# A decoder layer with mixture of experts: the expert block list in two parts, the first placed before the end of attention

**Profile.** One profiled execution on the slowest core, in us unless ns is written; L12 is line 12 of the kernel. 1 busy time (PEld: TensorE's weight loads), 2 busy tenths in 40 slices (PEclk: granted clock), 3 DMA queues, 4 the chain that ended last, 5 costly groups with the idle time before them and its releaser, 6 DMA issues.

```text
span 1130.9 us, 40204 instructions
## 1 busy us (share of the span) xinstructions
PE 966.9 (85%) x11750; PEld 699.8 (62%) x11751; DVE 891.6 (79%) x2556; ACT 729.7 (65%) x2268; POOL 562.2 (50%) x1174
## 2 busy tenths in 40 slices
PE   4889999999999999999999999999997588888810
PEld 2567666666666676766676666666665356656610
DVE  2589999999999999999999999999886344544448
ACT  3677777777777777777777777777763144444400
POOL 1245455544455544555554555444543177777730
PEclk9999999999999999999999999999998599999965
DMA  5000000000000000000000000000010233333349
GB/s 174 11 16 21 21 18 21 21 18 23 19 18 23 18 19 23 18 21 21 18 21 21 18 22 20 18 23 18 14 48 20 69 105 102 104 105 102 104 155 320
DMA packets 69215, 55.15 MB, mean 49 GB/s; under 512 B 10433, under 2 KB 63425, under 8 KB 69185
## 3 DMA queue, kind: packets, MB, share of 16 engines
q1 hardware_dynamic: 50944, 31.58, 10.0%
q0 software_dynamic: 8704, 17.91, 4.8%
q10 hardware_dynamic: 9536, 5.30, 1.6%
HBM read 32.66 MB, written 24.20 MB: 50 GB/s over the span
## 4 chain that ended last, share of the span: by engine, by line
PE 46%; DVE 21%; issue 18%; DMA 3%; SPq 2%; DVEq 2%; ACT 1%; POOL 1%; POOLq 0%; ACTq 0%
DVE max_x L744 6%; PE PS L403 6%; PE PS L371 6%; PE PS L359 6%; PE PS L537 4%; PE PS L383 3%; PE PS L483 3%; DVE t_x L776 2%; PE PS L471 2%; PE PS L488 2%; PE PS L492 2%; PE PS L408 2%; PE PS L559 2%; DMA made_rows<-rows_out,rows_in 2%; DVE tn_x L781 2%
## 5 line engine op out<-in xcount | busy, mean ns | idle before, releaser
L962 POOL TENSOR_SCALAR var_ln<-mv_ln 128x1 f32<-128x1 f32 x192 | 36.6, 191 | 301.4 <-DVE mv_ln L736 296.8
L1012 POOL DMA_INDIRECT made_rows<-rows_out,rows_in x144 | 138.1, 959 | 65.1 <-issue 38.8
L998 POOL DMA_INDIRECT sent_rows<-rows_sent,row_i x128 | 130.9, 1023 | 61.2 <-issue 42.0
L751 DVE TENSOR_TENSOR z_x<-PS,max_x 128x960 f32<-128x960 f32 x128 | 148.0, 1157 | 2.4
L596 ACT ACTIVATE e_x<-PS 120x512 f32<-120x512 f32 x256 | 145.6, 635 | 6.0 <-PE PS L371 5.7
L371 PE MATMUL PS<-pack_first,z_x 128*120 128x128 f32 x1024 | 147.5, 277 | 2.4 <-DVE z_x L751 2.4
L744 DVE TENSOR_REDUCE max_x<-PS 128x8 f32<-128x960 f32 x128 | 147.2, 1150 | 2.7 <-PE PS L359 2.5
L359 PE MATMUL PS<-k_x,q_x 32*128 32x480 f32 x512 | 139.3, 620 | 1.9 <-ACT z_s L607 1.9
L371 PEld LDWEIGHTS PS<-pack_first,z_x 128*120 128x120 f32 x1024 | 115.0, 138 | 14.9 <-issue 12.3
L965 POOL TENSOR_TENSOR rstd_ln<-var_ln,minus_half 128x1 f32<-128x1 f32 x192 | 106.7, 556 | 29.8 <-POOL var_ln L962 29.0
L607 ACT ACTIVATE z_s<-PS,nmax_s 128x63 f32<-128x63 f32 x512 | 111.7, 329 | 13.8 <-DVE nmax_s L763 8.0
(11 more groups left out here) (145 smaller groups left out, 2249.0 us busy)
## 6 DMA issues: line engine op xcount, KB each, us to landing
rows_in<-sent_rows SPq DMA_DIRECT2D x144, 64.5 KB, 1.9
back<-made_rows SPq DMA_DIRECT2D x32, 256.0 KB, 5.9
X<-x SPq DMA_DIRECT2D x64, 64.0 KB, 1.8
out<-X ACTq DMA_DIRECT2D x32, 128.0 KB, 5.6
ctx_now<-ctx SPq DMA_DIRECT2D x64, 60.0 KB, 1.8
made_rows<-rows_out,rows_in POOLq DMA_INDIRECT x144, 2.3
w_up<-gate_up SPq DMA_DIRECT2D x1, 2048.0 KB, 7.8
sent_rows<-rows_sent,row_i POOLq DMA_INDIRECT x128
```

The source lines that it names most:

```text
L751: nc.vector.tensor_tensor(z_x[:, part, :].rearrange("p (b h) k -> p b h k", b=2), SC[1 - half][:, :, 0:4 * SK].rearrange("p b (h k) -> p b ...
L998: nc.gpsimd.indirect_dma_start(sent[:, :], bass.IndirectOffsetOnAxis(row_i[:, s:s + 1], 0), rows_sent[:, s, :], None).then_inc(S["f_sent"] ...
L1012: nc.gpsimd.indirect_dma_start(made[:, :], bass.IndirectOffsetOnAxis(rows_in[:, u, a, D:W].bitcast(U32), 0), rows_out[:, u, a, :], None).t ...
```

**Old kernel.**

- median of 3 runs: 1132.41 us (1131.51 to 1133.24)
- the profiled execution: 1132.77 us, span 1130.9 us
- PE busy: 966.9 us (85%)
- DVE busy: 891.6 us (79%)
- ACT busy: 729.7 us (65%)
- POOL busy: 562.2 us (50%)
- chain that ended last: PE 46%, DVE 21%, issue 18%, DMA 3%

**Task.**

```python
x = x + self_attention(layernorm(x))             # 8 heads, window 32, sink
x = x + cross_attention(layernorm(x), ctx)       # 16 heads of 8 channels
n = layernorm(x)
top_vals, top_idx = top_k(n @ router.T, 2)       # 16 experts
gates = sigmoid(top_vals)
# each (token, expert) pair: h = silu(gate) * up ; y = h @ down[expert]
x = x + sum_s gates[s] * expert[top_idx[s]](n) + shared_expert(n)
```

**Modification.** The block list is now made in two parts. The first covers 96 blocks that are certain from the counts known at step 62 (only whole blocks of each expert are counted): 15 links on DVE, placed at five points of each of the steps 62 and 63, two transposes on PE at the head of cross-attention in step 64, and a copy into `table`. SyncE waits for that table and for the rows sent up to the 58th tile, and then loads the first eight pairs. PE no longer waits for the whole table before its first pair. The second part (the other 48 blocks) is made in pieces by DVE during the pairs 1 to 9, transposed by PE at pair 11, copied at pair 13 and waited for at pair 15 (PE) and before pair 24 (SyncE). The 16 region fills all come from SyncE, one behind each load of the pairs 8 to 23; ScalarE issues none. The 16 transfers that fill the spare region are one. Of the links' functions the diff below shows some; those left out are of the same kind.

```diff
@@ -49,6 +49,8 @@
 W = D + 1
 TOKENS = TILES * P
 PLACES = ROWS // P
+FIRST = 96
+MAGIC = 1.5 * 2.0 ** 23
 assert ROWS % P == 0 and PLACES * PLACES <= 1 << 24
...
@@ -291,28 +291,28 @@
                 sp.wait_ge(S["x_T_ps"], t)
                 sp.dma_start(ctx_now[:], A["ctx"][t, :, :]).then_inc(S["ctx_in"], 16)
 
-            for b in range(SPARE):
-                sp.dma_start(sent[DUMMY + b * P:DUMMY + (b + 1) * P, :], A["c_fill"][(E + b) * P:(E + b + 1) * P, :].bitcast(F32)).then_inc(S["zeroed"], 16)
-            sp.wait_ge(S["zeroed"], 16 * SPARE)
-            sp.wait_ge(S["t_tail"], 1)
-            for e in range(0, E // 2, 2):
-                fill_tail(sp, e)
-            sp.wait_ge(S["f_sent"], 32 * TILES)
-            sp.wait_ge(S["t_table"], 1)
-
+            sp.dma_start(sent[DUMMY:ROWS, :], A["c_fill"][E * P:, :].bitcast(F32)).then_inc(S["zeroed"], 16)
             def load(j, u):
                 both = sp.value_load(entry(0, j), min_val=0, max_val=PLACES * PLACES - 1)
                 for a, r in enumerate((both % PLACES, both // PLACES)):
                     sp.dma_start(rows_in[:, u, a, :], sent[bass.ds(r * P, P), :]).then_inc(S[f"e_in{u}"], 16)
 
 
+            sp.wait_ge(S["t_table"], 1)
+            sp.wait_ge(S["f_sent"], 32 * (LOOP_TO - SKEW["ffn"]))
             for j in range(RING):
-                if j < E // 2:
-                    sp.wait_ge(S[f"tail{j}"], 32)
                 load(j, j)
-                if E // 2 + 2 * j < E:
-                    fill_tail(sp, E // 2 + 2 * j)
-            with sp.Fori(1, PAIRS // RING) as r:
+            sp.wait_ge(S["t_tail"], 1)
+            for r in range(1, 3):
+                for u in range(RING):
+                    sp.wait_ge(S[f"e_out{u}"], r * 32)
+                    load(r * RING + u, u)
+                    fill_tail(sp, (r - 1) * RING + u)
+            sp.wait_ge(S["f_sent"], 32 * TILES)
+            sp.wait_ge(S["t_filled"], 16 * E)
+            sp.wait_ge(S["t_table"], 2)
+            sp.wait_ge(S["zeroed"], 16)
+            with sp.Fori(3, PAIRS // RING) as r:
                 for u in range(RING):
                     sp.wait_ge(S[f"e_out{u}"], r * 32)
                     load(r * RING + u, u)
...
@@ -383,6 +383,10 @@
                             mm = pe.matmul(scores[b:b + WIN], q_s[64 * kv:64 * kv + 64, b:b + WIN],
                                            k_s[64 * kv:64 * kv + 64, :, b:b + 2 * WIN], start=False, stop=True, tile_position=(64 * kv, b))
                     mm.then_inc(S["s_sc"], 1)
+                if isinstance(i, int) and i == LOOP_TO + 2:
+                    pe.wait_ge(S["f_base"], b_f)
+                    rows_of(1, FIRST)
+                    pe.wait_ge(S["t_table"], 1)
                 if runs("cross", i):
                     wait(pe, "x_q", n_x)
                     wait(pe, "x_k", n_x)
@@ -493,15 +497,14 @@
                 if runs("cross", i):
                     cross_transposes(3)
 
+            def rows_of(part, blocks):
+
+                pe.wait_ge(S["t_offsets"], part)
+                for r in range(2):
+                    mm = pe.transpose(M3[0:1, 2 * P + r * PAIRS:2 * P + r * PAIRS + blocks // 2], entries[0:blocks // 2, r:r + 1], ident[0:blocks // 2, 0:blocks // 2])
+                mm.then_inc(S["t_rows"], 1)
+
             steps_of(pe, step)
-
-
-            pe.wait_ge(S["t_full"], 1)
-            pe.matmul(M3[:, 0:E], tri[:, 1, :], full[:], start=True, stop=True).then_inc(S["t_blocks"], 1)
-            pe.wait_ge(S["t_offsets"], 1)
-            for r in range(2):
-                mm = pe.transpose(M2[0:1, r * PAIRS:(r + 1) * PAIRS], entries[0:PAIRS, r:r + 1], ident[0:PAIRS, 0:PAIRS])
-            mm.then_inc(S["t_rows"], 1)
 
 
             XT, HT = PS[:, 0, :], PS[:, 1, :]
...
@@ -526,6 +529,10 @@
 
             def pair(j, u):
                 static = isinstance(j, int)
+                if static and j == 11:
+                    rows_of(2, BLOCKS - FIRST)
+                if static and j == 15:
+                    pe.wait_ge(S["t_table"], 2)
                 if static or u == 0:
                     expert_at.clear()
                 look_up(j, u, -1)
...
@@ -666,10 +673,6 @@
 
             XT, HT = PS[:, 0, :], PS[:, 1, :]
             GU = [PS[:, 5, :], PS[:, 6, :]]
-            act.wait_ge(S["t_tail"], 1)
-            for e in range(1, E, 2):
-                fill_tail(act, e)
-
             def pair(j, u):
                 static = isinstance(j, int)
                 if not static or 0 <= j - 1 < PAIRS:
...
@@ -735,6 +740,102 @@
+            def summed_up(sums, n):
+
+                for k, by in enumerate((1, 2, 4, 8)):
+                    dve.wait_ge(S["t_step"], n + k)
+                    nc.vector.tensor_tensor(sums[:, (k + 1) % 2, E:], sums[:, k % 2, E:], sums[:, k % 2, E - by:2 * E - by], ALU.add).then_inc(S["t_step"], 1)
+
+            def list_first(p):
+
+                if p == 0:
+                    dve.wait_ge(S["f_base"], LOOP_TO - SKEW["ffn"])
+                    nc.vector.tensor_tensor(count[:], base[:], base0, ALU.subtract).then_inc(S["t_step"], 1)
+                if p == 1:
+                    dve.wait_ge(S["t_step"], 1)
+                    nc.vector.tensor_scalar(blocks[:], count[:], 1.0 / P, (0.5 - P / 2) / P, ALU.mult, ALU.add).then_inc(S["t_step"], 1)
+                if p == 2:
+                    dve.wait_ge(S["t_step"], 2)
+                    nc.vector.tensor_scalar(ends[:, 0, E:], blocks[:], MAGIC, MAGIC, ALU.add, ALU.subtract).then_inc(S["t_step"], 1)
+                if p == 3:
+                    dve.wait_ge(S["t_step"], 3)
+                    nc.vector.tensor_scalar(weight[:], ends[:, 0, E:], -1.0, float(REGION // P), ALU.mult, ALU.add).then_inc(S["t_step"], 1)
+                    summed_up(ends, 4)
...
+                if p == 8:
+                    dve.wait_ge(S["t_step"], 13)
+                    nc.vector.scalar_tensor_tensor(out=entries[:, 0:1], in0=at[:, 1:2], scalar=float(PLACES), in1=at[:, 0:1], op0=ALU.mult, op1=ALU.add).then_inc(S["t_step"], 1)
+                    nc.vector.scalar_tensor_tensor(out=entries[:, 1:2], in0=of[:, 1:2], scalar=float(E), in1=of[:, 0:1], op0=ALU.mult, op1=ALU.add).then_inc(S["t_step"], 1)
+                    dve.wait_ge(S["t_step"], 15)
+                    dve.sem_inc(S["t_offsets"], 1)
+                if p == 10:
+                    dve.wait_ge(S["t_rows"], 1)
+                    nc.vector.tensor_copy(table[:, :, 0:FIRST // 2], M3[0:1, 2 * P:2 * P + 2 * PAIRS].rearrange("p (r j) -> p r j", j=PAIRS)[:, :, 0:FIRST // 2]).then_inc(S["t_table"], 1)
+
+            def list_some(at, i):
+
+                if isinstance(i, int) and LOOP_TO <= i < LOOP_TO + 2:
+                    list_first(5 * (i - LOOP_TO) + at)
+                if isinstance(i, int) and i == LOOP_TO + 2 and at == 0:
+                    list_first(10)
+
+            def list_rest(p):
+
+                if p == 0:
+                    nc.vector.tensor_scalar(clipped[:], ends[:, 0, :], float(FIRST), None, ALU.min).then_inc(S["t_step"], 1)
+                    nc.vector.tensor_tensor(count[:], base[:], base0, ALU.subtract).then_inc(S["t_step"], 1)
+                if p == 1:
+                    dve.wait_ge(S["t_step"], 17)
+                    nc.vector.tensor_tensor(taken[:, 0:E], clipped[:, E:], clipped[:, E - 1:2 * E - 1], ALU.subtract).then_inc(S["t_step"], 1)
...
+                if p == 4:
+                    summed_up(ends_b, 23)
...
+                if p == 9:
+                    dve.wait_ge(S["t_rows"], 2)
+                    nc.vector.tensor_copy(table[:, :, FIRST // 2:], M3[0:1, 2 * P:2 * P + 2 * PAIRS].rearrange("p (r j) -> p r j", j=PAIRS)[:, :, 0:(BLOCKS - FIRST) // 2]).then_inc(S["t_table"], 1)
+
             def step(i):
                 n_s, n_x, n_xo, n_f = (done(s, i) for s in ("self", "cross", "xout", "ffn"))
                 b_f = before("ffn", i)
@@ -761,6 +862,7 @@
...
                     nc.vector.tensor_scalar(nmax_s[:], rowmax[:], minus_sink[:], None, ALU.min).then_inc(S["s_max"], 1)
+                list_some(0, i)
                 if runs("cross", i):
                     cross_max(0)
                 if runs("ffn", i):
@@ -769,6 +871,7 @@
                     nc.vector.tensor_copy(logit[:], M1[:, 0:E]).then_inc(S["f_logit"], 1)
                 if runs("cross", i):
                     cross_less(0)
+                list_some(1, i)
                 by_block = t_x[:].rearrange("p (m r) -> p m r", r=32)
                 if runs("xout", i):
                     wait(dve, "x_pv", n_xo)
...
@@ -866,45 +972,18 @@
             steps_of(dve, step)
 
 
-            chain = [0]
-
-            def link(ins):
-                chain[0] += 1
-                ins.then_inc(S["t_step"], 1)
-                dve.wait_ge(S["t_step"], chain[0])
-
             dve.wait_ge(S["w_late"], 16 * 2)
             dve.wait_ge(S["f_base"], TILES)
             nc.vector.tensor_copy(tail[:], base[0:1, :]).then_inc(S["t_tail"], 1)
```

(105 more changed lines are left out.)

**After the run.** The edit hardly moved the run time (+0.24%).

The changed kernel takes 1135.11 us (median of 20 runs, 1130.54 to 1138.25) against 1132.43 us before (20 runs, 1129.93 to 1134.29): ratio 1.0024, 95% interval 1.0013 to 1.0036. It is slower by 2.7 us. The profiled execution took 1133.95 us, its span is 1132.1 us, against 1132.77 and 1130.9 us before. Busy times hardly moved: PE 966.4 us, DVE 893.6, ACT 729.1, POOL 560.5.

What follows compares the result with a forecast made beforehand. Attention filling PE and DVE up to about 883 us, then an expert stage paced by GpSimd's stores, 2.55 us per pair. 1132.4 - 9.7 + 2.7 + 1.0 + 0.3 = 1126.7 us; range 1123.0 to 1129.8 in 8 cases of 10.

Steps and rivals of the forecast that it cites:

- Fills between loads hide behind eight pairs of buffers: Expert stage: region fills issued between the loads of pairs would be hidden by eight pairs of buffers; no cost entered.
- The pause at the hand-over: Between attention's last addition into X and the first expert transpose: PE starts near 883.8 us, gaining 9.7 us.
- an earlier rise of the clock: From first expert transpose to first store, 12.0 us: perhaps 1 us less if PE's missing pause lifts the clock sooner.
- The links in attention: Fifteen links put into two full attention steps, 0.23 us apart, together 3.5 us, of which 2.7 us counted.
- PE's stop: Third step: PE transposes, then waits for DVE's copy of the table before cross attention; about 1 us more.
- The second part's links: Pairs 1 to 9, on a half idle DVE and ahead of few stores: 0.3 us more.
- The way to slower that I had named: Broken PE and DVE interlocking 6 us, first stores delayed 2, low clock 3: 1133.7 us; slower given 0.03.

**Why the prediction was wrong.**

The forecast was 1126.7 us, and 0.90 for faster; measured are 1135.1 us against 1132.4 before, slower by 0.24%.

**The main cause.** The change puts each of the 16 region fills behind the loads of one of the pairs 8 to 23, all from SyncE. A pair of loads alone took SyncE 1.8 us, with a fill 3.07 us, and the stores, which pace the expert stage, need 2.53 us per pair. So for 16 pairs the loads were the slowest stage, and from the 13th pair on PE waited for `rows_in` at most of them, 0.3 to 1.4 us each. From the load of pair 8 (902.44 us) to that of pair 24 (955.20 us) there were 52.8 us, 3.0 of them behind the last fill, where SyncE waits 1.8 us for the fills to land; 16 pairs of stores need 40.5, so the loads fell 12.3 us behind. The stores from first to last took 190.9 us instead of 182.4: 8.5 us of it came through, and the difference of 3.8 is what the pairs already loaded hid. SyncE waited for a free buffer only before the first of these loads, so this is its own time. With the fills in one block ahead of the ninth load they took 185.6 us, and the kernel 1129.3 us, 5.8 less than the changed one and faster than before (ratio 0.9977, 0.9966 to 0.9989). With that block kept and sixteen dummy transfers of the same size put between those loads it took 1139.7 us, and with dummies of one row each 1152.3 us, while fewer bytes moved: what is short is SyncE's own time, not DMA bandwidth.

**The step that failed** is "Fills between loads hide behind eight pairs of buffers". A ring of buffers hides a delay once; it does not hide a rate. The term was entered as 0, without a figure for SyncE's time per pair, and measured 8.5 us. It could have been read from the trace before: loads with fills between them are 3.07 us apart there, more than the 2.55 us per pair that the forecast gives the stores. It did no harm there, as PE at half clock was as slow.

**The pause at the hand-over: right.** Forecast was a gain of 9.7 us with perhaps 1 us more by an earlier rise of the clock. From the last addition into X to the first store it was 22.3 us and is 11.5: 10.7 us gained. 9.9 us of it are the pause before the first transpose, the rest is from there to the first store (12.0 to 11.2 us). The earlier rise of the clock came too: counted from the first transpose it rose from half to full after about 7.7 us instead of 9.6, an estimate from its means (0.64 in 892.3 to 895.3 us here, 0.85 in 902.0 to 905.5 us before).

**The links in attention: near in total, by two errors that partly cancel.** Forecast were 2.7 us for fifteen links and 1.0 us for PE's stop, 3.7 together. For the links DVE's 27.12 us busy of 30 would have left 3.1 of their 3.5 us and not 2.7; the traces show less than either: steps 62 and 63 grew by 1.1 and 0.7 us, 1.8 us together. Step 64 grew by 3.7 us, 0.8 for the stop itself and 2.8 because TensorE ran at 1.2 GHz from about 846 to 857 us; 0.7 us came back in the steps 65 and 66. Together 4.8 us. In the one profiled execution with the stop and without the fall of the clock the same five steps cost 1.9 us. With the transposes moved into step 63, where PE waits anyway, the step is 11.94 us long as before, and the kernel takes 1131.7 us. I had reckoned with the stop and not with a fall of the clock behind it. Why it falls behind the same stops in some executions and not in all stays open. Whether that is why the changed kernel's runs spread over 7.7 us, where those of before spread over 4.4, stays open too: without the stop eleven of twelve runs lie within 4.5 us, but the twelfth 3.7 us above them.

**The second part's links: right.** They were given 0.3 us on the stores and cost nothing that shows. The first 18 stores, during which they ran, were 1.26 us apart, without a gap.

**The sum, from the two traces:** attention +4.8, hand-over -10.7, pace of the stores +8.5, behind the last store +0.3: +2.9 us, against 2.7 measured. (In the profiled execution the steps before had happened to end 1.6 us earlier, so the spans differ by 1.2 only.) That the sum meets the difference of the medians so closely is in part luck, as it comes from one execution of each kernel, and those of the changed kernel differ by up to 7.7 us. The way to slower that I had named was broken interlocking in attention, late first stores and a clock that stays low in the first pairs. It is not what happened: the first store came 7.6 us earlier, the links cost 1.8 us and not 6, and the clock fell in attention and not there. The block of fills and the moved transposes were not run together; if their gains add, they give about 1126 us, an estimate (1129.3 less 3.4).

**What to carry to other kernels.**

When work is spread between the items of a loop that feeds a pipeline, add up the issuing engine's whole time per item, its register work too, and compare it with the pace of the slowest stage: buffers cover a delay of a few items, never a longer period. Sixteen small transfers spread out cost more here than the same sixteen in a row, since in a row they fell mostly into time in which that engine had nothing to do. And where PE has to stop for another engine's result, place the stop where it already waits: moved there it cost no step time here.

**What was not expected of the hardware.**

- A transfer of one row (516 bytes) behind each pair of loads held SyncE longer than one of 128 rows (64.5 KB): a load cycle of 3.80 us against 3.06. The Trainium skill, "DMA: Bandwidth & Descriptors", section "Why a DMA increments its semaphore by 16 and not by 1", says that a transfer which is not spread over all 16 engines makes the issuing sequencer write the rest of the semaphore's increment itself. The 0.79 us of the single-row transfer against 0.55 us would fit that; no run here separates it from other causes or shows on how many engines the single row was spread.
- A stop of PE of 0.6 us behind one of 1.0 us was followed in three of four profiled executions by about 10 us at half clock (mean 0.57 to 0.66 in 845 to 857 us), in a stretch where the kernel before kept full clock; the price was 2.8 us. In the fourth the same two stops left the clock at 1.00.
